# One convolution per row of m instead of one per row pair, with the interpolation moved to the copies of q

### What is the reference?

```python
u_k = x + up(g * u_LH) + up(g * u_HL)              # m = g * (u_LH + u_HL), up is linear
y = jnp.einsum('bchw,oc->bohw', u_k, conv_w) + conv_b[None, :, None, None]
t = jnp.moveaxis(y, 1, -1)
mu = jnp.mean(t, axis=-1, keepdims=True)
var = jnp.mean((t - mu) ** 2, axis=-1, keepdims=True)
t = (t - mu) / jnp.sqrt(var + _LN_EPS) * ln_w + ln_b
return jnp.moveaxis(jax.nn.relu(t), -1, 1)
```

### Which lines change?

Before, q of two output rows came from matmuls of 128 x 64 by 128 columns, over m rows r and r+1 on the two halves of the partitions. After, every row of m is convolved by itself: rows of even number lie on partitions 0 to 63 and rows of odd number on 64 to 127, and four 64 x 64 matmuls per segment write the lower row of both tiles to one bank (`mixed_low`) and the upper row to another (`mixed_high`). ScalarE multiplies the lower one by the row's factor while it copies, in two instructions of 320 columns (one per output row), and VectorE multiplies the upper one and adds it, in two more. VectorE's product of `w_cent` with the factors becomes a copy of 16 factors. For each image and step 3 even and 2 odd rows of m are loaded, where two loads of 4 rows each were before. The buffers of x and m hold one step instead of two, and the first rsqrt of a step is split over two places in ScalarE's order. The TensorE and SyncE loops go over single steps.

```diff
-        m_rows = sb("m_rows", [P, 2, B, RG, L])
-        w_rows = sb("w_rows", [P, 2, WCOLS, C])
+        m_rows = sb("m_rows", [P, B, 3, L])
+        row_w = sb("row_w", [P, 2, GPS // B, 2, 2])
...
-                if not (isinstance(step, int) and step < 2):
-                    sp.wait_ge(y_done, TPS * step - 2 * TPS + t + 1)
-                sp.dma_start(x_rows[r % 2 * C:(r % 2 + 1) * C, u, b, r // 2],
-                             x[b, :, bass.ds(low, 2), :]).then_inc(xr_landed[u][b], 16)
-
-            def load_m(step, u, b):
-
-                if not (isinstance(step, int) and step < 2):
-                    sp.wait_ge(q_done[1], TPS // 2 * step - TPS + RG // 2 * b + RG // 2)
-                for s in range(2):
-                    src = m_dram[b * C:(b + 1) * C, bass.ds(RG * step + s, RG), :]
-                    sp.dma_start(m_rows[s * C:(s + 1) * C, u, b], src).then_inc(mr_landed[u][b], 16)
+                if not (isinstance(step, int) and step == 0):
+                    sp.wait_ge(y_done, TPS * step - TPS + t + 1)
+                sp.dma_start(x_rows[r % 2 * C:(r % 2 + 1) * C, 0, b, r // 2],
+                             x[b, :, bass.ds(low, 2), :]).then_inc(xr_landed[b][r // 2], 16)
+
+            def load_m(step, b):
+
+                if not (isinstance(step, int) and step == 0):
+                    sp.wait_ge(mixed, GPS * step - GPS + GPS // B * (b + 1))
+                of_batch = m_dram[b * C:(b + 1) * C]
+                for odd in range(2):
+                    n = 2 if odd else 3
+                    src = of_batch[:, bass.ds(RG * step + odd, n, step=2), :]
+                    sp.dma_start(m_rows[odd * C:(odd + 1) * C, b, 0:n], src).then_inc(mr_landed[b], 16)
...
-                for h in range(2):
-                    if not (isinstance(p, int) and p == 0 and k < 4):
-                        pe.wait_ge(y_copied, 2 * TPS * p + k - 3 + h)
-                    for s in range(*QSEGS[h]):
-                        low = SEGLOW[s]
-                        for t in range(2):
-                            last = nc.tensor.matmul(q_bank(k, h)[MB * t:MB * t + MB, s - QSEGS[h][0], :],
-                                                    m_rows[:, u, b, r + t, low:low + MB],
-                                                    w_rows[:, u, 2 * (r + t):2 * (r + t) + 2, :].rearrange("p g c -> p (g c)"),
-                                                    start=True, stop=True)
-                    last.then_inc(q_done[h], 1)
+                if not (isinstance(n, int) and n == 0 and k < 4):
+                    pe.wait_ge(y_copied, TPS * n + k - 3)
                 pe.sem_inc(unit_open, 1)
+                for s, low in enumerate(SEGLOW):
+                    for t, odd, slot, dst in ((0, 0, r // 2, mixed_low(k)), (1, 1, r // 2, mixed_low(k)),
+                                              (0, 1, r // 2, mixed_high), (1, 0, r // 2 + 1, mixed_high)):
+                        last = nc.tensor.matmul(dst[MB * t:MB * t + MB, s, :],
+                                                m_rows[odd * C:(odd + 1) * C, b, slot, low:low + MB],
+                                                w_cent[odd * C:(odd + 1) * C, :],
+                                                start=True, stop=True, skip_group_check=True)
+                last.then_inc(mixed, 1)
+
+            def conv_x(n, k):
+
+                b, r = k // RG, k % RG
+                pe.wait_ge(xr_landed[b][r // 2], 32 * n + 32)
+                pe.wait_ge(low_scaled, 2 * GPS * n + k + 2)
+                if not (isinstance(n, int) and n == 0 and k < 4):
+                    pe.wait_ge(y_copied, TPS * n + k - 2)
+                pe.sem_inc(unit_open, 1)
...
+            def up(n, k):
+
+                pe.wait_ge(q_made, 2 * GPS * n + k + 2)
+                pe.sem_inc(unit_open, 1)
...
-                nc.scalar.copy(q_sb[:, k // 2 % 2, QSEGS[0][0]:QSEGS[0][1]], q_bank(k, 0)).then_inc(q_copied[0], 1)
+                w = row_w[:, k // TPS % 2, k % RG // 2, 0]
+                for g in range(2):
+                    nc.scalar.mul(q_row(k, g), mixed_low(k), w[:, g:g + 1]).then_inc(low_scaled, 1)
...
-                nc.vector.tensor_copy(q_sb[:, k // 2 % 2, QSEGS[1][0]:QSEGS[1][1]], q_bank(k, 1)).then_inc(q_copied[1], 1)
+            def add_high(p, k):
+
+                w = row_w[:, k // TPS % 2, k % RG // 2, 1]
+                for g in range(2):
+                    dve.wait_ge(mixed, TPS * p + k // 2 + 1)
+                    dve.wait_ge(low_scaled, 2 * TPS * p + k + g + 1)
+                    nc.vector.scalar_tensor_tensor(q_row(k, g), mixed_high, w[:, g:g + 1], q_row(k, g),
+                                                   ALU.mult, ALU.add).then_inc(q_made, 1)
...
-                for k in range(tiles):
+                for k in range(0, tiles, 2):
...
-                    if k % 2 == 0 and not (last and k == tiles - 2):
-                        copy_q(p, k + 2)
...
+                    if not (last and k == tiles - 2):
+                        add_high(p, k + 2)
+                    for back, t in behind:
+                        normalise(back, t)
```

More of the change, by code:

```diff
@@ L46 @@
 SEGLOW = [0, 51, 103, 155, L - MB]
-QSEGS = [(0, 3), (3, 5)]
+NSEG = len(SEG)
 PAIRS = L + 1
@@ L55 @@
 TPS = B * RG
+GPS = TPS // 2
 STEPS = PAIRS // RG
 TRIPS = STEPS // 2
-WCOLS = 2 * RG
+WCOLS = 4 * RG // 2
 CHUNKS = 2
@@ L120, in row_weights @@
 def row_weights():
-    f = np.zeros((2, C, PAIRS, 2), np.float32)
+    f = np.zeros((2, C, PAIRS // 2, 2, 2), np.float32)
     seen = np.zeros(H, int)
@@ L132, in row_weights @@
                 seen[h] += 1
-                f[0, :, pair, g], f[1, :, pair, g] = -a, -b
+                f[pair % 2, :, pair // 2, :, g] = -a, -b
     assert (seen == 1).all()
@@ L269, in build @@
         m_done = sem("m_done")
-        xr_landed = [[sem(f"xr_landed{i}{b}") for b in range(B)] for i in range(2)]
-        mr_landed = [[sem(f"mr_landed{i}{b}") for b in range(B)] for i in range(2)]
+        xr_landed = [[sem(f"xr_landed{b}{i}") for i in range(RG // 2)] for b in range(B)]
+        mr_landed = [sem(f"mr_landed{b}") for b in range(B)]
         z_stored = [[[sem(f"z_stored{g}{b}{i}") for i in range(2)] for b in range(B)] for g in range(2)]
         wr_done = sem("wr_done")
-        q_done = [sem(f"q_done{h}") for h in range(2)]
-        q_copied = [sem(f"q_copied{h}") for h in range(2)]
+        mixed = sem("mixed")
+        low_scaled = sem("low_scaled")
+        q_made = sem("q_made")
         y_done = sem("y_done")
@@ L309, in y_bank, with mixed_low, q_row @@
             return banks[:, t % 4, :]
-        def q_bank(k, h):
-            n = QSEGS[h][1] - QSEGS[h][0]
-            return banks[:, (k + h) % 4, 0:n * P].rearrange("p (s m) -> p s m", s=n)
+        def mixed_low(k):
+            return banks[:, k % 4, 0:NSEG * C].rearrange("p (s c) -> p s c", s=NSEG)
+        mixed_high = banks[:, 5, 0:NSEG * C].rearrange("p (s c) -> p s c", s=NSEG)
+        def q_row(k, g):
+            return q_sb[:, k // 2 % 2, :, g * C:(g + 1) * C]
         v_bank = banks[:, 4, 0:CW]
@@ L388, in _, with load_x @@
                     image(p, k)
-            def load_x(step, u, t):
+            def load_x(step, t):
                 b, r = t // RG, t % RG
@@ L410, in _ @@
                 sp.wait_ge(m_stored[u], 16 * (C // 2))
-            for u in range(2):
-                load_m(u, u, 0)
+            load_m(0, 0)
             for i in range(NIMG - M_LAG, NIMG - 3):
@@ L416, in _, with step @@
             for t in range(TPS):
-                load_x(0, 0, t)
-            for i in range(NIMG - 3, NIMG - 1):
+                load_x(0, t)
+            for i in range(NIMG - 3, NIMG):
                 store_m(i, i % 2)
[L420 to L423, removed]
             for u in range(2):
                 sp.wait_ge(m_stored[u], 16 * (NIMG // 2))
-            for u in range(2):
-                load_m(u, u, 1)
-            def step(n, u):
+            load_m(0, 1)
+            def step(n):
                 for t in range(TPS):
                     if t % RG == 0:
[L433 to L440, removed]
+                        load_m(n, t // RG)
+                    load_x(n, t)
+            for n in range(1, 4):
+                step(n)
+            with sp.Fori(4, STEPS - 1) as n:
+                step(n)
             sp.wait_ge(tail_stored, 16 * TAIL * 2 * NTAIL)
-            step(STEPS - 1, 0)
+            step(STEPS - 1)
         @block.gpsimd
@@ L650, in conv_x_ready @@
[L650 to L656, removed]
-                pe.sem_inc(unit_open, 1)
-            def conv_x(k):
-                u, b, r = k // TPS, k % TPS // RG, k % RG
+                    pe.wait_ge(mr_landed[b], 32 * n + 32)
+                if not (isinstance(n, int) and n == 0 and k < 4):
+                    pe.wait_ge(y_copied, TPS * n + k - 3)
@@ L665, in conv_x @@
                         nc.tensor.matmul(y_bank(k + t)[g * C:(g + 1) * C, :], w_cent[rows, :],
```

(161 more changed lines are left out.)

8 lines of the change are left out of this document (2 added, 6 removed).

### Where does the old version spend its time?

How to read it: one execution, slowest core, us unless ns; L and a number is a source line. 1 busy time by engine, 2 the same in 40 slices (tenths; PEclk the granted TensorE clock), 3 DMA queues, 4 the chain that set the end, 5 groups by cost and what they waited for, 6 DMA issues and landing times.

```text
span 1858.4 us, 131567 instructions
## 1 busy us (share of the span) xinstructions
PE 1744.8 (94%) x53696; PEld 1325.4 (71%) x53696; DVE 1386.4 (75%) x2790; ACT 1403.8 (76%) x2355; POOL 573.0 (31%) x1054
## 2 busy tenths in 40 slices
PE   6899999999999859999999999999999999999994
PEld 6798999999999846666666666666666666666662
DVE  2688888888888536777777777777777777777774
ACT  3799999999999547777777777777777776777774
POOL 0000000000000012454554544545445445455455
PEclk9899999999999779999999999999999999999996
DMA  5699999999999478999999999999999999999984
GB/s 183 224 287 297 290 291 285 287 293 292 287 287 289 137 188 241 297 294 301 298 295 299 300 292 301 298 298 299 293 302 299 293 298 300 291 301 299 300 239 128
DMA packets 285520, 514.45 MB, mean 277 GB/s; under 512 B 36520, under 2 KB 200744, under 8 KB 285480
## 3 DMA queue, kind: packets, MB, share of 16 engines
q1 hardware_dynamic: 235272, 377.40, 69.2%
q0 software_dynamic: 50208, 136.52, 21.9%
HBM read 343.11 MB, written 170.66 MB: 276 GB/s over the span
## 4 chain that ended last, share of the span: by engine, by line
PE 36%; DMA 30%; issue 14%; DVE 10%; ACT 4%; POOL 2%; SPq 2%; POOLq 1%; DVEq 1%; ACTq 0%
DMA out_dram<-z 21%; PE banks L515 13%; DMA y<-in_x_dram 9%; PE banks L526 8%; DVE z L1068 5%; PE banks L665 3%; PE banks L644 3%; DVE z L1014 3%; PE banks L675 3%; PE banks L690 3%; ACT y L848 2%; POOL out_dram L465 2%; PE banks L708 2%; ACT y_sq L844 1%; DVE var L1027 1%
## 5 line engine op out<-in xcount | busy, mean ns | idle before, releaser
L465 POOL DMA_DIRECT2D out_dram<-z x1038 | 566.8, 547 | 607.0 <-DVE z L1014 292.8
L515 PE MATMUL banks<-bands,y 64*64 64x70 f32 x16384 | 476.7, 223 | 47.9 <-DMA y<-in_x_dram 26.3
L515 PEld LDWEIGHTS banks<-bands,y 64*64 64x64 f32 x16384 | 452.9, 134 | 60.2 <-issue 59.6
L526 PE MATMUL banks<-sums,x_rows 64*64 64x70 f32 x16384 | 487.2, 224 | 8.0 <-issue 7.3
L526 PEld LDWEIGHTS banks<-sums,x_rows 64*64 64x64 f32 x16384 | 459.4, 133 | 12.0 <-issue 7.8
L1068 DVE TENSOR_TENSOR z<-banks,y 128x512 f32<-128x512 f32 x520 | 357.2, 688 | 141.2 <-ACT y L848 79.5
L848 ACT ACTIVATE y<-banks,b_scaled,lnw_col 128x512 f32<-128x512 f32 x520 | 407.4, 784 | 0.0
L675 PEld LDWEIGHTS banks<-up_w,q_sb 64*64 64x64 f32 x10400 | 267.9, 133 | 143.0 <-issue 143.0
L838 ACT COPY q_sb<-banks 128x384 f32<-128x384 f32 x260 | 124.4, 478 | 320.8 <-PE banks L644 320.8
L844 ACT ACTIVATE y_sq<-banks,b_cent 128x512 f32<-128x512 f32 x520 | 359.4, 691 | 1.4 <-PE banks L675 0.6
L644 PE MATMUL banks<-w_rows,m_rows 128*64 128x128 f32 x5200 | 342.6, 278 | 18.1 <-DVE w_rows L1007 18.1
(11 more groups left out here) (40 smaller groups left out, 1286.9 us busy)
## 6 DMA issues: line engine op xcount, KB each, us to landing
x_rows<-in_x_dram SPq DMA_DIRECT2D x520, 256.0 KB, 6.0
out_dram<-z POOLq DMA_DIRECT2D x1038, 128.0 KB, 5.7
y<-in_x_dram SPq DMA_DIRECT2D x256, 512.0 KB, 5.1
m_rows<-m_scratch SPq DMA_DIRECT2D x260, 259.0 KB, 4.7
m_scratch<-m_out SPq DMA_DIRECT2D x128, 259.0 KB, 4.9
x_rows<-in_x_dram SPq DMA_DIRECT2D x8, 192.0 KB
sums<-in_bands_dram SPq DMA_DIRECT2D x1, 536.0 KB, 9.1
x_rows<-in_spread_dram SPq DMA_DIRECT2D x1, 512.0 KB
```

Source lines behind the costliest of these rows:

```text
L465: pool.dma_start(out[b, :, bass.ds(low + g, 1), :].rearrange("c h w -> c (h w)"), z[g * C:(g + 1) * C, u if r >= 0 else 1 - u, t, :]).then ...
L515: last = nc.tensor.matmul(h_bank(q)[HB * c:HB * c + HB, :, HB * k + at:HB * k + at + n], x_in[rows, s, k, P * q + HB * c:P * q + HB * c + HB],
L526: last = nc.tensor.matmul(w_bank(v)[HB * c:HB * c + HB, :, HB * (k // 2) + at:HB * (k // 2) + at + QW], hfilt[rows, s % 2, q, 1 - f, P * b ...
```

### What were the times without the change?

| what | value |
|---|---|
| median of 3 runs | 1855.92 us (1844.03 to 1862.32) |
| profiled execution, own time | 1860.11 us |
| its span | 1858.4 us |
| TensorE matmul busy | 1744.8 us (94%) |
| weight loads busy | 1325.4 us (71%) |
| VectorE busy | 1386.4 us (75%) |
| ScalarE busy | 1403.8 us (76%) |
| GpSimd busy | 573.0 us (31%) |
| moved by DMA | 514.45 MB, mean 277 GB/s |

### Faster or slower?

Change in run time: -5.9%.

The kernel after took 1744.84 us, the median of 4 runs (1741.51 to 1751.41), beside 1857.37 us for the kernel before (4 runs): a ratio of 0.9409, with a 95% interval of 0.9353 to 0.9466. That is about 110 us less. The forecast was 1791 us with a range of 1750 to 1858: the right way, but too small, and just outside the range.

A forecast was written before the change was run, and what follows sets the result against it. TensorE's order of work and the transfers were taken to bound the second half together. A pair falling from 4.42 to about 4.17 us gave 260 x 0.25 = 65 us less: 1791 us, range 1750 to 1858.

The forecast's parts named there:

- What bounds it: Second half: TensorE's order of work and the transfers bound it together, so a gain needs both to shrink.
- at the same rate is 4.42 to 4.08 us: Second-half transfers: fewer rows of m cut a pair from 1283 to 1186 KB, so from 4.42 to 4.08 us.
- What TensorE gives back: Second-half m matmuls, 40 smaller pieces instead of 20: between 0.12 and 0.56 us less a pair, estimate 0.3.
- the floor of the transfers: Second half: moving 1186 KB a pair at the unchanged rate takes 4.08 us.
- the two prices: New m matmuls, from the up matmuls' 30 ns: 1.19 us for 40, or 0.75 us scaled to 64 of 102 columns.
- The added work on ScalarE and VectorE: Second-half copies and additions: ScalarE 3.20 to 3.5 us busy a pair, VectorE 3.31 to about 3.9, both under 4.1.
- The slower side, with 4.6 us a pair: Variance steps: late VectorE and ScalarE hold TensorE before the up matmuls; 4.6 us a pair, 1905 us; slower 0.15.

### Why the time fell by 6% and not by 3.5%

**The main cause.** The gain is the shorter hold of the m matmuls on TensorE, whose order of work set the pace of the second half. Start to start they went from 1.24 to 0.72 us a pair, and the mean pair from 4.41 to 4.02 us. When the kernel before had only these matmuls shortened, to 0.73 us (64 instead of 128 columns), it took 1756.0 us beside 1857.1, with a mean pair of 4.05 us. When the kernel after had them lengthened to 1.18 us, it took 1845.0 beside the same 1857.1, with a mean pair of 4.29 us; some 20 us of that time were pauses at the start of the second half, which the profile doesn't explain. The measured result, 1744.8 us, stands beside the first.

**What bounds it: half wrong.** The forecast said that TensorE's order and the transfers bound the kernel together, from a TensorE busy for 198 of 200 us and a DMA share of 0.98. TensorE was right. The transfers were not a bound: with 7.6% of the bytes left out of the kernel before, the share fell to 0.91 and the ratio of the times was 0.9994; with them put back into the kernel after, the engines moved 326 GB/s, and the second half took 12 us more (1056.0 against 1043.9 us), with VectorE waiting 10.9 us for stores and TensorE 5.0 us for VectorE in a stretch of 800 us. So the fewer bytes were worth nothing at the old pace and about 0.7% at the new one; each figure of the traces is one execution. This misreading put a floor of 4.08 us under the pair, which the kernel went through (4.02 us). The first step that failed is therefore "at the same rate is 4.42 to 4.08 us": the rate of 297 GB/s was what the kernel asked for, not what the engines could give. The profile before had a hint: a load of x landed 6.0 us after its issue, while the buffers let it be issued more than a step of 17.7 us ahead. One would expect a queue that is the bottleneck to use that lead up; no run here tests this as a rule. The Trainium skill, "DMA: Bandwidth & Descriptors", section "Specifications", gives about 358 GB/s as the limit of one core's HBM traffic; the 326 GB/s measured here lie below it, and the 297 of before well below.

**What TensorE gives back: the term that was too small.** This term made most of the miss: the floor of the transfers alone would have let the kernel reach 1768 us, but the forecast of TensorE, 0.3 us a pair, stops at 1778 before anything is taken off for waits. The forecast priced one recorded matmul of the quarter shape (64x64 by 102 columns) by its busy share, 32.1 us / 1080 = 30 ns, and came to between 0.12 and 0.56 us a pair, with 0.3 as the estimate. The start-to-start time of the same matmuls in the timeline is 1.00 us for 40, 25 ns, and 0.89 us or 22 ns in the kernel after; the new ones of 64 columns take 0.72 / 40 = 18 ns. Busy time is modelled and counts each group's tail into the next, so a price from it is too high. But the larger fault was the choice between the two prices. Scaled with the columns, the forecast had 0.75 us for the new m matmuls, close to the measured 0.72; the 0.3 that it went on with stands for 1.01 us. The m matmuls gave 0.52 us, and the up matmuls, which the forecast held fixed, another 0.11.

**The 0.11 us of the up matmuls** weren't isolated by a run. In the kernel before, also when its m matmuls had 96 or 64 columns, the up matmuls took 1.00 us in the mean (0.99 to 1.03) to the start of the next group, which was in full-height 128x64 shape; in the kernel after, also with the m matmuls made longer, 0.89 us to a group that is in 64x64 shape like themselves. The Trainium skill, "TensorEngine Tiling (Array Packing)", section "Key Properties", says that changing the tiling mode drains TensorE. The traces agree with that, at 0.1 us for this change, but they show only these two neighbours.

**The added work on ScalarE and VectorE: right in kind.** Forecast were 3.5 and about 3.9 us of busy time a pair; measured, 177.75 / 50 = 3.56 and 176.66 / 50 = 3.53. The scaling took 524 ns each against 0.40 us forecast, the addition 544 ns against 0.53 us. The forecast for VectorE left out that its product of the weights, 682 ns once a step and so 0.17 us a pair, becomes a copy of 159 ns. Both engines stay under the pair's 4.02 us.

**The slower side, with 4.6 us a pair, did not come, but its mechanism is there in small.** VectorE, late in the step that also computes the variance, holds TensorE before the spread matmuls (not before up, as forecast). The waits of TensorE's matmuls in the kernel after, from 900 to 1700 us (us in total, times, longest):

```profile
PE banks L704 <- DVE r_parts L1069: 32.7, 49, 0.7
PE banks L660 <- ACT q_sb L846: 0.7, 2, 0.5
```

49 times in 800 us is once a step of 16 us, 0.67 us each, or 0.16 us a pair. The mean pair lies 0.26 us above the undisturbed one (4.02 and 3.76), and this wait is the larger part of it; before, it lay 0.06 us above (4.41 and 4.35). So the undisturbed pair saved 0.59 us and the mean pair 0.39. Put by steps: of four pairs, the two quickest take 3.72 us in the median, one 3.99, and the one that waits for VectorE 4.60, no less than the slowest before (4.57). That the longer m matmuls raised the mean pair by only 0.27 us of the 0.46 which they added agrees with it: the wait for `r_parts` was gone, so a part of what was added filled time that had been waited.

### What carries over to other kernels?

Price a group of matmuls by the time from its first start to the next group's in the timeline of TensorE, never by busy time over count. A DMA share near 1 doesn't say that transfers bound a kernel: take bytes away and see, and put them back once the kernel is faster. When two resources look full, cut the work of one and leave the other: one run of that kind tells more than both shares. Compare the pace of the steady part as well as the whole time: the whole held 8 us of a lower clock at the turn in one execution, and 20 us of pauses at a start in another.

### What did the runs show of the hardware?

- The DMA share saturates before the rate does. Shares of 0.98, 0.98 and 1.01 went with 297, 311 and 326 GB/s in three kernels with the same transfers for each pair (the kernel before, with 96 columns in its m matmuls, and the kernel after with all rows of m loaded).
- The granted clock at the turn between the halves was 0.50 (1.2 GHz) in some executions and 1.00 in others: the same 64 recorded matmuls of 96 columns took 421 ns each (median) in the kernel before and 275 ns in the kernel after and in the kernel before with fewer loads. From 600 to 625 us TensorE had been busy for 20.2, 22.3 and 20.3 us, so that doesn't tell them apart.
- Four 64x64 matmuls by 64 columns, in float32 and on the four quarters of the array, follow each other at 18 ns a recorded instruction (0.72 us for 40) at the granted clock of 1.00, though pairs of them write to one PSUM bank from different halves of the partitions.
- In 128x64 shape, 20 recorded instructions took 1.24, 0.98 and 0.73 us at 128, 96 and 64 columns: about 0.26 us for every 32 columns and 0.2 us fixed.
